# Keys projected ahead of queries, stacking in halves with score units between, and values taken later

### Which function is being tuned?

```python
qkv = (x @ qkv_w + qkv_b).reshape(B, N, 3, H, dk)          # N = 375, H = 8, dk = 16
q, k, v = (jnp.moveaxis(qkv, (2, 3), (0, 2))[i] for i in range(3))
scores = jnp.einsum('bhnd,bhmd->bhnm', q, k) * scale
M = jnp.max(scores, axis=-1) - jnp.mean(scores, axis=-1)
_, top_idx = jax.lax.top_k(M, n_top)                        # n_top = 93 of 375 rows
attn = jax.nn.softmax(jnp.where(row_sel[..., None], scores, -1000000000.0), axis=-1)
```

### What was edited?

The keys are projected first, into bank 7, and the queries into bank 6. The sum over the rows of x goes into the last column of the turned x, so the key projection itself gives the keys' sum, and a matmul of one column, a tensor and two memsets go. A pair is stacked in two halves, keys and queries, each its own step with its own semaphore, and each bank is evicted by an instruction of its own (eight of 376 columns a batch in place of four of 752). Steps of other work can stand between the halves. The values of batches 2 and 3 are projected in the steps of the first choice. The word lists of TensorE, ScalarE and VectorE are rearranged; on VectorE, no maximum of batch 3 stands ahead of the first choice.

```diff
@@ -56,7 +56,7 @@
 S_ONE = 4 * 128
 S_END = S_ONE + 1
 WARM = 4
-KSUM = 400
+LATE_V = 2
 WARM_ROUNDS = 4
 
 P_ID, P_W, P_BQ, P_END = 0, 128, 128 + 3 * C, 129 + 3 * C
@@ -72,21 +72,21 @@
...
     "PE":
-    "a0 a0 a0 a0 s0 s0 a0 s0 a0 s0 s0 a1 s0 s0 a1 a1 s0 s0 s0 a1 s0 s0 s1 a1 s1 s1 s1 a2 s1 a1 s1 s1 a2 a2 s1 s1 "
-    "s1 a2 s1 s1 s2 a2 s2 s2 s2 a3 a2 s2 s2 s2 s2 a3 s2 a3 s2 s2 s2 a3 c0 c0 s3 c0 c0 c0 c0 c0 c0 c0 a3 c0 a3 s3 "
-    "c0 c0 f0 f0 c0 f0 s3 f0 f0 s3 f0 f0 f0 s3 f0 f0 f0 s3 f0 f0 f0 s3 f0 f0 f0 f0 f0 s3 f0 f0 f1 s3 c0 f0 f1 s3 "
...
+    "a0 a0 a0 a0 a0 s0 s0 a0 s0 a0 s0 s0 a1 s0 a0 s0 a1 s0 s0 a1 s0 a1 s0 a1 s0 s1 s1 a1 s1 a1 s1 s1 a2 s1 a1 s1 "
+    "a2 s1 s1 a2 s1 a2 s1 a2 s1 s2 s2 a2 s2 a2 s2 s2 a3 s2 s2 a3 s2 s2 a3 s2 s2 s2 a3 c0 a3 a3 a3 c0 c0 c0 c0 c0 "
+    "c0 c0 c0 a2 c0 s3 a3 c0 c0 f0 f0 c0 f0 s3 f0 f0 s3 f0 f0 f0 s3 f0 f0 f0 s3 f0 f0 f0 s3 f0 f0 f0 f0 f0 s3 f0 "
...
     "ACT":
-    "a0 a0 a0 f0 a0 a0 a0 a1 a1 a1 a1 a1 a2 a1 a2 a2 a2 a2 a2 a3 f0 a3 a3 a3 a3 a3 f0 f0 f0 f0 f0 f0 f0 f0 f0 f0 "
+    "a0 a0 a0 f0 a0 a0 a1 a0 a1 a1 a1 a1 a2 a1 a2 a2 a2 a2 a3 a3 f0 a3 a3 a3 a2 a3 f0 f0 f0 f0 f0 f0 f0 f0 f0 f0 "
...
@@ -105,10 +105,10 @@
...
     "DVE":
-    "a0 a0 s0 s0 s0 s0 s0 s0 k0 m0 s0 a1 s0 a1 s0 s0 s0 s0 s1 s1 k1 s1 s1 k0 s1 k2 s1 m0 s1 a2 s1 a2 s1 s1 s1 s1 "
...
+    "a0 a0 s0 s0 s0 s0 s0 s0 k0 m0 s0 s0 a1 s0 a1 s0 s0 s0 s1 s1 k1 s1 s1 k0 s1 k2 s1 m0 s1 s1 a2 s1 a2 s1 s1 s1 "
...
@@ -215,7 +215,6 @@
-        xsum = sb("xsum", [128, B])
@@ -305,11 +304,10 @@
-        s_end = sem("s_zero_columns")
-             "x_turned xT k_mean kneg q_proj k_proj v_proj q_hi k_hi v q_lo k_lo pair stack scores maxed".split()}
+             "x_turned xT kneg q_proj k_proj v_proj q_hi k_hi v q_lo k_lo k_pair q_pair stack scores maxed".split()}
@@ -355,6 +353,13 @@
 
             return max(0, n - 1 if n < UNITS * CHOICES[0][1] else n)
 
+        def stacks_done(n):
+
+            return 4 * (n // 2) + 3 * (n % 2)
+
+        def value_bank(b):
+            return 4 if b == B - 1 else 5
+
         def choice_bank(g):
             return 3 * g
 
@@ -435,43 +440,40 @@
                     pe.wait_ge(s_id, 16)
                 pe.wait_ge(s_x[b], 16)
                 if b:
-                    pe.wait_ge(A["stack"], HP * b - 1)
+                    pe.wait_ge(A["stack"], stacks_done(HP * b - 1))
                 for t in range(NT):
                     last = tr(ps[:, 4, TP * t:TP * t + TP], x[0:TP, b, t, :], ident[0:TP, 0:TP])
                 last.then_inc(A["x_turned"], 1)
                 yield
                 if b == 0:
-                    pe.wait_ge(s_end, 2)
                     pe.wait_ge(s_w0, 16)
                 else:
-                    pe.wait_ge(A["v"], b)
+                    pe.wait_ge(A["stack"], stacks_done(HP * b))
                 pe.wait_ge(A["xT"], b + 1)
-                mm(ps[:, 5, 0:NE], wqkv[:, 0:C], xT[u][:], start=True, stop=True).then_inc(A["q_proj"], 1)
-                mm(ps[:, 4, KSUM:KSUM + 1], wqkv[:, C:2 * C], xsum[:, b:b + 1], start=True, stop=True).then_inc(A["k_mean"], 1)
-                yield
-                if b:
-                    pe.wait_ge(A["stack"], HP * b)
-                mm(ps[:, 6, 0:NE], wqkv[:, C:2 * C], xT[u][:], start=True, stop=True).then_inc(A["k_proj"], 1)
+                mm(ps[:, 7, 0:NE], wqkv[:, C:2 * C], xT[u][:], start=True, stop=True).then_inc(A["k_proj"], 1)
+                yield
+                mm(ps[:, 6, 0:NE], wqkv[:, 0:C], xT[u][:], start=True, stop=True).then_inc(A["q_proj"], 1)
                 yield
                 if b == 0:
                     pe.wait_ge(s_sel, 1)
+                else:
+                    pe.wait_ge(A["v"], min(b, LATE_V))
                 for p0 in (0, 2):
-                    pe.wait_ge(A["q_lo"], b + 1)
-                    pe.wait_ge(A["k_lo"], b + 1)
                     if p0:
-                        pe.wait_ge(A["stack"], HP * b + 2)
-                    for k, n in enumerate("qk"):
+                        pe.wait_ge(A["stack"], stacks_done(HP * b + 2))
+                    for k, n in ((1, "k"), (0, "q")):
+                        pe.wait_ge(A[n + "_lo"], b + 1)
                         for part in range(2):
                             for p in (p0, p0 + 1):
                                 rows = slice(2 * DK * p, 2 * DK * p + 2 * DK)
                                 last = mm(ps[:, 4 + 2 * (p % 2) + k, 0:NE], sel[rows, 2 * k + part, :], parts[n][part][rows, :],
                                           start=(part == 0), stop=(part == 1))
-                                if k and part:
-                                    last.then_inc(A["pair"], 1)
-                    yield
-                pe.wait_ge(A["stack"], HP * b + 3)
+                                if part:
+                                    last.then_inc(A[n + "_pair"], 1)
+                        yield
+                pe.wait_ge(A["stack"], stacks_done(HP * (b if b < LATE_V else B - 1) + 3))
                 for t in range(NT):
-                    last = mm(ps[0:TP, 5, C * t:C * t + C], xT[u][:, TP * t:TP * t + TP], wqkv[:, 2 * C:3 * C], start=True, stop=True)
+                    last = mm(ps[0:TP, value_bank(b), C * t:C * t + C], xT[u][:, TP * t:TP * t + TP], wqkv[:, 2 * C:3 * C], start=True, stop=True)
                 last.then_inc(A["v_proj"], 1)
                 yield
 
@@ -481,7 +483,7 @@
                     if readers_of_scores(n):
                         pe.wait_ge(A["maxed"], readers_of_scores(n))
                     p, t = divmod(unit, NT)
-                    pe.wait_ge(A["stack"], HP * b + p + 1)
+                    pe.wait_ge(A["stack"], stacks_done(HP * b + p + 1))
                     for j in range(2):
                         rows = slice(HALF * j, HALF * j + K3)
                         last = mm(ps[0:TP, score_banks(n) + j, 0:NE], stack_of(b, p, 0)[rows, TP * t:TP * t + TP],
@@ -511,7 +513,7 @@
                         pe.wait_ge(W["exp"], UNITS * b - 1 + half)
                     else:
                         pe.wait_ge(s_msel, 1)
-                        pe.wait_ge(A["stack"], HP * B)
+                        pe.wait_ge(A["stack"], stacks_done(HP * B))
                         pe.wait_ge(A["v"], B)
                     for k in range(2):
                         last = mm(ps[:, turned_banks(half) + k, 0:NE], msel[:, HP * (b - CHOICES[CHOICE_OF[b]][0]) + 2 * half + k, :], mask[CHOICE_OF[b]][:],
@@ -752,33 +754,34 @@
             def project(b):
                 u = b % 2
                 act.wait_ge(A["x_turned"], b + 1)
-                fn(xT[u][:, 0:N], ps[:, 4, 0:N], ACT.Identity, accum_out=xsum[:, b:b + 1]).then_inc(A["xT"], 1)
+                fn(xT[u][:, 0:N], ps[:, 4, 0:N], ACT.Identity, accum_out=xT[u][:, N:N + 1]).then_inc(A["xT"], 1)
                 yield
                 if b:
-                    act.wait_ge(A["pair"], HP * b)
+                    act.wait_ge(A["k_pair"], HP * b)
+                    act.wait_ge(A["q_pair"], HP * b)
+                act.wait_ge(A["k_proj"], b + 1)
+                fn(kneg[:, b:b + 1], ps[:, 7, N:N + 1], ACT.Copy, scale=-1.0 / N).then_inc(A["kneg"], 1)
+                act.wait_ge(A["kneg"], b + 1)
+                fn(parts["k"][0][:], ps[:, 7, 0:NE], ACT.Identity, bias=kneg[:, b:b + 1]).then_inc(A["k_hi"], 1)
+                yield
                 if b == 0:
                     act.wait_ge(s_w0, 16)
                 act.wait_ge(A["q_proj"], b + 1)
-                fn(parts["q"][0][:], ps[:, 5, 0:NE], ACT.Identity, bias=bqT).then_inc(A["q_hi"], 1)
-                yield
-                act.wait_ge(A["k_mean"], b + 1)
-                fn(kneg[:, b:b + 1], ps[:, 4, KSUM:KSUM + 1], ACT.Copy, scale=-1.0 / N).then_inc(A["kneg"], 1)
-                act.wait_ge(A["kneg"], b + 1)
-                act.wait_ge(A["k_proj"], b + 1)
-                fn(parts["k"][0][:], ps[:, 6, 0:NE], ACT.Identity, bias=kneg[:, b:b + 1]).then_inc(A["k_hi"], 1)
+                fn(parts["q"][0][:], ps[:, 6, 0:NE], ACT.Identity, bias=bqT).then_inc(A["q_hi"], 1)
                 yield
                 if b == 0:
                     act.wait_ge(s_one, 1)
-                for p in range(HP):
-                    act.wait_ge(A["pair"], HP * b + p + 1)
-                    fn(stacks[b // BG][:, b % BG, p], ps[:, 4 + 2 * (p % 2):6 + 2 * (p % 2), 0:NE], ACT.Identity,
-                       bias=one_col[:]).then_inc(A["stack"], 1)
-                    if p % 2:
-                        yield
+                for p0 in (0, 2):
+                    for k, done in ((1, "k_pair"), (0, "q_pair")):
+                        for p in (p0, p0 + 1):
+                            act.wait_ge(A[done], HP * b + p + 1)
+                            fn(stack_of(b, p, k), ps[:, 4 + 2 * (p % 2) + k, 0:NE], ACT.Identity,
+                               bias=one_col[:]).then_inc(A["stack"], 1)
+                    yield
                 if b == 0:
                     act.wait_ge(s_v, 2 * B)
```

(6 more changed lines are left out.)

### What does the profiler show before the change?

One profiled execution on the slowest core, in us unless ns is written; L12 is line 12 of the kernel. 1 busy time (PEld: TensorE's weight loads), 2 busy tenths in 40 slices (PEclk: granted clock), 3 DMA queues, 4 the chain that ended last, 5 costly groups with the idle time before them and its releaser, 6 DMA issues.

```text
span 296.3 us, 4161 instructions; the slowest of 8 cores (294.1 to 296.3 us)
## 1 busy us (share of the span) xinstructions
PE 262.5 (89%) x1434; PEld 182.5 (62%) x1434; DVE 172.6 (58%) x507; ACT 154.9 (52%) x337; POOL 27.9 (9%) x53
## 2 busy tenths in 40 slices
PE   6698898881599997899999899999999999999992
PEld 3454544541344533543554359879979989998991
DVE  0467767569986789788473645483737622541221
ACT  2333324232048585588588566856456556545550
POOL 7050100100000010211020210120100000000000
PEclk9755555555589799999999999999999999999998
DMA  4657900000000000000000004000310040004000
GB/s 105 137 147 276 270 26 1 0 1 2 0 0 0 2 0 0 2 1 0 2 0 0 3 2 104 2 0 0 60 60 3 2 104 15 0 0 107 13 2 14
DMA packets 9820, 10.85 MB, mean 37 GB/s; under 512 B 2068, under 2 KB 6408, under 8 KB 9800
## 3 DMA queue, kind: packets, MB, share of 16 engines
q1 hardware_dynamic: 9800, 10.59, 14.0%
HBM read 10.18 MB, written 0.41 MB: 36 GB/s over the span
## 4 chain that ended last, share of the span: by engine, by line
PE 75%; DVE 10%; ACT 10%; DMA 2%; issue 2%; SPq 0%; ACTq 0%
PE ps L699 14%; PE ps L713 14%; PE ps L487 6%; ACT ex L791 4%; DVE maxes L997 4%; PE ps L598 4%; PE ps L548 4%; PE ps L602 4%; PE ps L467 3%; PE ps L531 3%; PE ps L619 3%; PE ps L474 2%; DMA early<-in_early 2%; PE ps L449 2%; PE ps L454 2%; PE ps L427 2%
## 5 line engine op out<-in xcount | busy, mean ns | idle before, releaser
L895 ACT ACTIVATE moe_hidden<-ps,mb 128x188 f32<-128x188 f32 x128 | 45.6, 414 | 27.2 <-PE ps L699 27.0
L997 DVE TENSOR_REDUCE maxes<-ps 125x2 f32<-125x750 f32 x48 | 43.5, 935 | 23.4 <-PE ps L487 23.4
L699 PE MATMUL ps<-h2nT,mw 128*128 128x188 f32 x256 | 51.5, 325 | 0.0
L713 PE MATMUL ps<-moe_hidden,mw 128*128 128x188 f32 x256 | 50.6, 323 | 0.0
L713 PEld LDWEIGHTS ps<-moe_hidden,mw 128*128 128x128 f32 x256 | 42.2, 190 | 1.3
L791 ACT ACTIVATE ex<-ps 125x750 f32<-125x750 f32 x48 | 36.1, 796 | 13.0 <-PE ps L531 12.5
L699 PEld LDWEIGHTS ps<-h2nT,mw 128*128 128x128 f32 x256 | 41.9, 190 | 0.5 <-issue 0.2
L940 POOL TENSOR_TENSOR rstd<-veps,mhalf 94x2 f32<-94x2 f32 (+1 forms) x20 | 15.2, 758 | 185.9 <-DVE veps L1040 185.9
L1206 DVE TENSOR_TENSOR gated<-ps,gate_bc 128x188 f32<-128x188 f32 x28 | 9.9, 353 | 28.1 <-PE ps L713 28.0
L548 PE MATMUL ps<-ex,v 125*32 125x375 f32 x192 | 20.1, 490 | 0.0
L427 PE MATMUL ps<-ones_f 128*128 128x376 f32 x16 | 9.7, 755 | 10.6 <-DVE choose_work L1013 9.4
(11 more groups left out here) (174 smaller groups left out, 398.9 us busy)
## 6 DMA issues: line engine op xcount, KB each, us to landing
mw<-in_W SPq DMA_DIRECT2D x1, 2048.0 KB
gate_bc<-gate_scratch SPq DMA_DIRECT2D x4, 376.0 KB, 4.9
gate_bc<-gate_scratch SPq DMA_DIRECT2D x4, 282.0 KB, 4.4
x<-in_x SPq DMA_DIRECT2D x4, 187.5 KB
w<-in_ffn_w SPq DMA_DIRECT2D x2, 256.0 KB, 4.1
mask_rows_loaded<-in_consts SPq DMA_DIRECT2D x1, 384.0 KB, 5.8
gate_bc<-gate_scratch SPq DMA_DIRECT2D x4, 94.0 KB, 3.8
out<-h SPq DMA_DIRECT2D x4, 94.0 KB
```

The source lines that it names most:

```text
L699: last = mm(ps[:, ring_bank(done), NB * k:NB * k + NB], mw1[:, e, 128 * f:128 * f + 128], h2nT[b][:], start=True, stop=True)
L713: last = mm(ps[:, output_bank(b, e), 0:NB], mw2[:, e, f, :], mh[e % 2][:, f, :], start=(f == 0), stop=(f == NF - 1))
L895: fn(mh[e % 2][:, f, :], ps[:, ring_bank(2 * done + half), NB * k:NB * k + NB], ACT.Relu, bias=mb1[:, NF * e + f:NF * e + f + 1]).then_inc ...
L997: vv.tensor_reduce(maxes[0:TP, t, b, 2 * p:2 * p + 2], ps[0:TP, bank:bank + 2, 0:N], AX.X, ALU.max).then_inc(A["maxed"], 1)
```

### How long did it take before?

| what | value |
| --- | --- |
| time, median of 3 | 299.22 us (297.16 to 299.81) |
| profiled execution, its own time and the span of its slowest core | 298.41 us, span 296.3 us |
| spans of the eight cores | 294.1 to 296.3 us |
| busy in the span: TensorE, VectorE, ScalarE, GpSimd | 262.5, 172.6, 154.9, 27.9 us |
| 12.6 to 20.9 us: TensorE busy, VectorE busy, granted clock | 7.78, 5.21 us, 0.50 |
| 56.7 to 67.2 us | 9.40, 6.51 us, 0.50 |
| 67.2 to 82 us | 5.39, 13.93 us, 0.50 |
| 82 to 90 us | 7.69, 6.51 us, 0.93 |
| 90 to 296 us | 194.19, 113.52 us, 0.99 |
| one row maximum (L997), mean | 0.94 us |
| one score unit (L487) at half clock, in the chain of waits | 0.62 to 0.68 us |
| one eviction of a pair's two banks (L774), 752 columns, mean | 0.88 us |
| the value matmuls of one batch (L474), in the chain of waits | 1.28 us |

### What happened to the run time?

Faster: a run takes 0.83% less time than it did.

The changed kernel takes 296.09 us (median of 8 runs, 294.6 to 298.52) against 298.88 us for the kernel before (8 runs): 0.9917 of it, 95% interval 0.9895 to 0.9938, so 2.5 us or 0.8% less. The forecast was 6.8 us less. The time lies inside the forecast range of 288 to 297 us, but the gain is less than half of the one forecast. The profiled execution took 295.93 us.

A forecast was written before the change was run, and what follows sets the result against it. The prediction took TensorE alternating with VectorE's maxima, then the selection chain, to bound the first part, and a nearly full TensorE the rest from 82 us. Gains of 7.7 us less 0.9 gave net 6.8 us: 292.4 us, range 288.0 to 297.0.

The forecast's parts named there:

- Waits hidden by stacking in halves: Before the selection: stacking in pieces of four, score units between, hides part of the maxima; 3.5 of 6.8 us TensorE idle.
- Mean matmuls and values of batch 2: Before the selection: three mean matmuls go, 0.7 us, and the values of batch 2 leave the path, 1.3 us.
- No maximum of batch 3 ahead of the choice: At the selection's start on VectorE: its copy no longer waits behind a maximum of batch 3, 1.8 us won.
- units that fall later: Counted against the gain: one or two units of batch 3 fall later, about 0.9 us.
- First stack: At the first stack: a 376-column bank evicted in about 0.58 us against 0.88 us for two banks; 0.4 us won.
- A shift of the selection should reach the end: From 82 us TensorE is nearly full, so an earlier selection should shorten the whole kernel; net 6.8 us.
- a tail for a clock that rises earlier: Faster tail: a denser TensorE makes the clock rise earlier, then under 288 us.
- The way to the slower side: Score units wait for second banks, 4.5 us; shorter pieces hide nothing; late values delay last units; about 302 us.
- The chain of the choice: The selection as a chain on VectorE of about 14.8 us, beginning at 67.10 us with a copy.

### Why the prediction missed

The main cause of the measured outcome: the change did bring the first choice forward by 7.1 us (median of the eight cores, 66.8 to 59.7 us), but 2.2 us of it are returned between the two masks on every core, and falls of TensorE's granted clock from 2.4 to 1.2 GHz after the choice cost the slowest core about another 2.4 us in the profiled executions. The result was 2.5 us where 6.8 were forecast. Of the 4.3 us between them, 0.6 lie ahead of the choice (7.1 us for 7.7), 1.3 in the price of the score unit that moved (2.2 us for 0.9), and 2.4 in the clock, for which the forecast had nothing.

- **Waits hidden by stacking in halves, 3.5 us forecast.** Mechanism right, and the waits hidden were more than forecast: in core 3 the idle time of TensorE ahead of the choice went from 6.6 to 1.9 us, 4.7 us. A term was missing beside it: a piece of four stacking matmuls takes 0.92 us where eight in one took 1.55, so 11 halves cost 1.6 us more. Net 3.1 us. One half of batch 3 also slipped behind the transposes (0.8 us less), and the score matmuls were busy 1.2 us more for a reason that is not shown.
- **Mean matmuls and values of batch 2, 0.7 + 1.3 us forecast.** The values' size holds roughly: with those of batch 2 put back ahead of the choice it began about 1 to 2 us later (1.7 us by the cores whose clock stayed at half until then, 2.1 us by the medians of all eight). The mean matmuls were not tried alone.
- **No maximum of batch 3 ahead of the choice, 1.8 us forecast, with 0.9 us against it for units that fall later.** The first part holds (transposes to copy 2.65 us before, 0.84 us after). The price was mis-sized: from the mask of the first choice to the end it took 214.5 us on cores with a steady clock, 212.3 before. The 0.9 us forecast is about the duration of one maximum, 0.94 us. But the twelfth maximum of batch 3 now stood behind a normalisation that waits for GpSimd, and the turn of the second choice on TensorE waited 1.47 us for it. With this maximum moved into VectorE's own wait, mask to end fell to 212.9 us; most of the 0.6 us left is the unit's own matmuls on TensorE (4.49 us of score matmuls between the masks instead of 4.06). With the unit and its maximum put back ahead of the first choice, it was 212.3 us, while the choice began about 2.4 us later: this step alone is a near exchange of equal times.
- **First stack, 0.4 us.** The first maximum began at 13.1 us before and 12.95 us after (medians of the cores): about 0.15 us. The eviction of a bank is 0.57 us as estimated, but the first score unit needs both the keys' and the queries' bank: in the chain of waits of core 3 three evictions, 1.51 us together, stand ahead of it, where one of 0.90 us stood before.
- **"A shift of the selection should reach the end": this is the step that failed most.** It took TensorE, busy from 82 us, as a fixed length. It is not: the granted clock can fall after the choice, and then a core takes 1.3 to 4.3 us more from mask to end than its neighbour with the same program. The prediction had a tail for a clock that rises earlier and none for one that falls later. In the profile of the kernel before, four of eight cores show such a fall, three of them masked by an early choice, so it could have been read there.
- **The way to the slower side** (score units waiting for their second bank, 4.5 us) did not happen; from 12.6 us to the transposes of the choice TensorE idles only 1.9 us. Its sum took 16 stacks, and 14 are evicted ahead of the choice. The chain of the choice, put at 14.8 us, took 15.5 us in both kernels, which changes nothing in the difference.

Shown: what goes back on every core, and what a fall costs a core. Not shown: a kernel that never falls, and why one core falls and its neighbour does not. Full matmuls between the attentions of batches 0 and 1 removed the falls at that place in all eight cores, but cost 1.5 us, and six cores fell later. With the maximum moved as well, seven of eight cores kept the clock and ended between 289.1 and 290.8 us, while the eighth ended at 294.9 us and set the time. Two of the four executions of that kernel had such a core and took 297.80 and 296.98 us; the two without one took 293.46 and 294.05 us. The kernel before took 299.32 us beside them, so without a fall that kernel gained 5.3 to 5.9 us. The 2.4 us for the clock in the change itself are a remainder over two profiles, not a measured difference of two kernels.

In the Trainium skill, "TensorE: Matmul & The Clock Gate", Part 1, the throttled state is the default that activity releases, and the same kernel is said to show different numbers of slow matmuls at its start from run to run. The traces agree with the latter in kind, though here it is the falls after the choice that differ: with one program three cores keep the full clock where five lose it at different times, and over eight executions the slowest core took 292.5 to 296.5 us. The former they bear out only in part: TensorE of core 3 was busy for 16.84 of 17.20 us and stayed at a granted clock of 0.50.

### What carries over to other kernels?

Work taken off one chain has to be priced where it lands: look at what stands ahead of it there, what waits behind it, and put it into a wait that its engine has anyway. Where the metric is the slowest of many cores, read every core of the profile, not only the page's: a state that some of the cores enter, others not, with the same program sets the time, and a gain ahead of it passes through only in part. Splitting a run of small matmuls to hide a wait costs something for each piece (here 0.15 us), so split only where there is a wait to hide.

### What did the runs show of the hardware?

- Eight small stacking matmuls in one piece took 1.55 us, four took 0.92 us, at half clock: twice four is 0.29 us more than eight.
- TensorE was busy for 16.84 of 17.20 us from 20.9 to 38.1 us in core 3 of the changed kernel, and the granted clock was 0.50 there; before it was busy for 15.03 us at the same clock. The denser work ran at the lower of the two levels as well.
- The clock fell in some cores and not in others after nearly the same work: in the stretch from 88 to 92 us core 1 was busy for 3.40 us and fell after it, core 6 for 3.30 us and kept the clock.
- One core in eight can set the time: with the twelfth maximum of batch 3 moved ahead of the normalisation and full matmuls between the attentions, executions with one core at a mean clock of 0.875 took 297.80 and 296.98 us, those without 293.46 and 294.05 us.
- A fall can last: core 1 of the changed kernel was at half clock for 17.1 us while TensorE was busy nearly all the time, and it cost 4.3 us.
